# Output-projection matmuls issued one at a time inside the attention loop, instead of sixteen in one block

## What was changed

The block of sixteen projection matmuls becomes a feed: one matmul at every fourth step (kt = 2, 6, 10, ...), behind the V matmuls, so one tile takes two pairs. The order of the layernorm parts over the pairs is moved to fit.

```diff
+        tfeed = {"ti": None, "ec": 0, "c": 0}
+
+        def tfeed_pump():
+            ti = tfeed["ti"]
+            if ti is None:
+                return
+            ec, c = tfeed["ec"], tfeed["c"]
+            ch, it = ti // 4, ti % 4
+            if c == 0:
...
+                if ti > 0 or ec > 0:
+                    ph.wait("tensor", s_v,
+                            woc_chk[(ti, ec - 1) if ec > 0 else (ti - 1, EC - 1)])
+            ph.op("tensor", lambda e, c=c, it=it, ec=ec,
+                  st=(c == 0), sp=(c == CT - 1):
+                  e.matmul(ps_w3[:],
+                           at3_sb[:, c * 512 + it * 128: c * 512 + it * 128 + 128],
+                           wo_sb[:, c * D + ec * 512: c * D + ec * 512 + 512],
+                           start=st, stop=sp),
+                  inc=(s_t if c == CT - 1 else None))
+            if c == CT - 1:
+                wo_t[ti] = s_t.n
+                ph.wait("vector", s_t, wo_t[ti])
+                ph.op("vector", lambda e, ec=ec:
+                      e.tensor_copy(wo3_sb[:, ec * 512:(ec + 1) * 512], ps_w3[:]), inc=s_v)
+                woc_chk[(ti, ec)] = s_v.n
+                tfeed["c"] = 0
+                tfeed["ec"] = ec + 1
+                if ec == EC - 1:
+                    p3a_Av(ti)
+                    tfeed["ti"] = None
+            else:
+                tfeed["c"] = c + 1
+
+        def tfeed_flush():
+            while tfeed["ti"] is not None:
+                tfeed_pump()
+
+        def tfeed_start(ti):
+            tfeed_flush()
+            tfeed["ti"] = ti
+            tfeed["ec"] = 0
+            tfeed["c"] = 0
...
                                     if qc >= 2:
                                         p3a_Bs(e3)
                                         p3a_C(e3)
-                                    p3a_stepT(t0)
-                                elif pj in (2, 4, 6):
-                                    k = pj // 2 - 1
-                                    p3a_As(t0 + k)
-                                    p3a_Bv(t0 + k)
-                                elif pj in (3, 5, 7):
-                                    k = (pj - 3) // 2
-                                    p3a_Bs(t0 + k)
-                                    p3a_C(t0 + k)
-                                    if k < 2:
-                                        p3a_stepT(t0 + k + 1)
+                                    p3a_x3load(t0)
+                                    tfeed_start(t0)
+                                elif pj == 3:
+                                    p3a_As(t0)
+                                    p3a_Bv(t0)
+                                    p3a_x3load(t0 + 1)
+                                    tfeed_start(t0 + 1)
+                                elif pj == 4:
+                                    p3a_Bs(t0)
+                                    p3a_C(t0)
+                                elif pj == 5:
+                                    p3a_As(t0 + 1)
+                                    p3a_Bv(t0 + 1)
+                                    p3a_x3load(t0 + 2)
+                                    tfeed_start(t0 + 2)
+                                elif pj == 6:
+                                    p3a_Bs(t0 + 1)
+                                    p3a_C(t0 + 1)
+                                elif pj == 7:
+                                    p3a_As(t0 + 2)
+                                    p3a_Bv(t0 + 2)
...
+                    if NP >= 8 and kt % 4 == 2:
+                        tfeed_pump()
                     ph.wait("scalar", s_sct, sct_chk)
...
             if qc >= 1:
                 t3b = 4 * (qc - 1) + 3
+                if NP >= 8:
+                    tfeed_flush()
+                    p3a_Bs(t3b - 1)
+                    p3a_C(t3b - 1)
                 p3a_x3load(t3b)
                 p3a_T_ec(t3b, 0)
```

More of the change, by code:

```diff
@@ L736, in p3a_stepT @@
             p3a_Av(ti)
+        tfeed = {"ti": None, "ec": 0, "c": 0}
[6 more added lines that the diff above has]
+            if c == 0:
+                if ec == 0:
+                    ph.wait("tensor", d_at3[ch % 2], at3_chk[ch])
+                    ph.wait("tensor", d_wo, wo_loaded)
+                if ti > 0 or ec > 0:
[29 more added lines that the diff above has]
+            tfeed["c"] = 0
         NPH = NP // 2
```

## What the kernel has to compute

```
h   = layernorm(layernorm(x)) * gamma + beta
q, k, v = h @ Wq, h @ Wk, h @ Wv            # 16 heads of 64
w   = softmax(q @ k^T / 8)                   # 4096 x 4096 for each head
x   = x + layernorm((w @ v) @ Wo)            # (w @ v) @ Wo is what the change moves
xs  = x shifted by one token;  n = layernorm(x), mixed with layernorm(xs) by mu_r, mu_k
x   = x + layernorm(sigmoid(xr @ W_r^T) * (relu(xk @ W_k^T)^2 @ W_v^T))
```

## Where the time went without the edit

| what | value |
|---|---|
| time, median of 2 runs | 3708.48 us (3705.12 to 3711.84) |
| profiled execution, its own time | 3709.93 us |
| its span, slowest core | 3708.4 us (other cores 3680.0 to 3699.8) |
| TensorE matmul busy | 2945.4 us, 79% |
| ScalarE busy | 2480.0 us, 67% |
| VectorE busy | 1318.7 us, 36% |
| granted TensorE clock, mean by core | 0.919 to 0.932 |

### Profiler output for the unedited kernel

The page is one execution under the profiler, slowest core; times in us unless marked ns, Lnnn a source line. Parts: engine busy times, 40 slices in busy tenths (PEclk is TensorE's granted clock), DMA queues, the critical chain, the costliest instruction groups (busy, mean ns, idle before and its releaser), DMA issues.

```text
span 3708.4 us, 38316 instructions; the slowest of 8 cores (3680.0 to 3708.4 us)
## 1 busy us (share of the span) xinstructions
PE 2945.4 (79%) x12322; PEld 922.5 (25%) x12322; DVE 1318.7 (36%) x1826; ACT 2480.0 (67%) x2803; POOL 107.7 (3%) x201
## 2 busy tenths in 40 slices
PE   0199998988888888889888888898988860776665
PEld 0034442222222222222222222222222210322222
DVE  3544442221422332332232233223224242455454
ACT  3422228998898888989789888888888840323324
POOL 1000000000000000000000000000000001000000
PEclk9599999999999999999999999899999975988887
DMA  8511111000001001000100100100010027133431
GB/s 196 173 29 46 46 35 36 11 5 26 30 18 34 28 24 36 23 24 21 40 30 18 35 27 23 36 23 23 22 40 25 18 71 130 45 69 57 97 74 68
DMA packets 138462, 168.22 MB, mean 45 GB/s; under 512 B 77840, under 2 KB 102416, under 8 KB 138272
## 3 DMA queue, kind: packets, MB, share of 16 engines
q1 hardware_dynamic: 110976, 92.31, 10.4%
q0 software_dynamic: 22688, 65.07, 6.6%
q10 hardware_dynamic: 4608, 8.39, 0.6%
HBM read 96.49 MB, written 67.14 MB: 44 GB/s over the span
## 4 chain that ended last, share of the span: by engine, by line
PE 59%; DVE 19%; issue 6%; SPq 4%; ACT 4%; DMA 3%; DVEq 2%; ACTq 1%; POOL 0%; POOLq 0%
PE ps_o L854 24%; PE ps_sc L788 16%; DVE stage L911 10%; PE ps_sc L423 6%; SPq L1058 4%; PE ps_w L631 3%; PE ps_sc L467 3%; PE ps_bcj L922 2%; DVEq L44 2%; PE ps_o L881 2%; ACT exp_sb L866 1%; DMA wk_sb<-wk 1%; DVE stage L893 1%; DVE xrT_sb L1089 1%; DMA xnT_sb<-xn_h 1%
## 5 line engine op out<-in xcount | busy, mean ns | idle before, releaser
L866 ACT ACTIVATE exp_sb<-ps_sc,bias_cols 128x1024 bf16<-128x1024 f32 x2048 | 2085.0, 1164 | 297.6 <-PE ps_sc L788 279.6
L854 PE MATMUL ps_o<-exp_sb,v_sb 128*65 128x512 bf16 x3840 | 1226.5, 402 | 17.9 <-DVE stage L893 17.9
L788 PE MATMUL ps_sc<-qtc_sb,kT_sb 64*128 64x512 bf16 x4096 | 823.1, 392 | 141.3 <-ACT exp_sb L866 40.2
L893 DVE COPY stage<-ps_o 65x512 f32<-65x512 f32 x128 | 82.2, 682 | 1440.8 <-PE ps_o L881 1440.8
L788 PEld LDWEIGHTS ps_sc<-qtc_sb,kT_sb 64*128 64x128 bf16 x4096 | 243.0, 93 | 1071.3 <-issue 1071.3
L854 PEld LDWEIGHTS ps_o<-exp_sb,v_sb 128*65 128x65 bf16 x3840 | 275.3, 111 | 495.4 <-issue 490.9
L911 DVE RECIPROCAL stage<-stage 1x512 f32<-1x512 f32 x112 | 367.1, 3315 | 5.4 <-issue 0.4
L1117 PE MATMUL ps_wo<-wrt_sb,xrT_sb 128*128 128x512 bf16 x512 | 139.5, 436 | 145.5 <-DVE xkT_sb L1098 83.6
L631 PE MATMUL ps_w<-wo_sb,at_sb 128*128 128x512 bf16 x512 | 150.8, 447 | 75.6 <-DVE wo_sb L639 67.8
L1179 PE MATMUL ps_wo<-wvt_sb,kact_sb 128*128 128x512 bf16 x512 | 127.8, 414 | 91.7 <-DVE gg_sb L1209 79.3
L435 ACT ACTIVATE qstage<-ps_sc,bqk_sb 128x512 bf16<-128x512 f32 x64 | 44.0, 687 | 218.3 <-PE ps_sc L423 218.3
(11 more groups left out here) (115 smaller groups left out, 1609.6 us busy)
## 6 DMA issues: line engine op xcount, KB each, us to landing
x_sb<-x SPq DMA_DIRECT2D x64, 512.0 KB, 4.7
x_h<-x1r_sb POOLq DMA_DIRECT2D x32, 512.0 KB, 2.9
x1c_sb<-x_h POOLq DMA_DIRECT2D x8, 2048.0 KB, 18.8
out<-ob_sb SPq DMA_DIRECT2D x8, 2048.0 KB, 11.7
xa_h<-xa_sb ACTq DMA_DIRECT2D x32, 256.0 KB, 4.8
qt_h<-qstage POOLq DMA_DIRECT2D x64, 128.0 KB, 2.2
qtc_sb<-qt_h SPq DMA_DIRECT2D x16, 512.0 KB, 4.2
attn_h<-attnb SPq DMA_DIRECT2D x128, 64.0 KB, 2.1
```

The lines of the kernel that those rows point to most:

```text
L788: e.matmul(ps_sc[:, (bp + r2) * 512:(bp + r2 + 1) * 512], kT_sb[lo:lo + 64, pj * S + kt * 128: pj * S + (kt + 1) * 128], qtc_sb[lo:lo + 64 ...
L854: e.matmul(ps_o[r2][0:65, :], v_sb[:, ktg * HW + hh * 65: ktg * HW + hh * 65 + 65], exp_sb[:, eo + r2 * 512: eo + r2 * 512 + 512], start=s ...
L866: e.activation(exp_sb[:, eo:eo + 1024], ps_sc[:, bp * 512:(bp + 2) * 512], AF.Exp, bias=bias_cols[:, pj:pj + 1], scale=0.125),
L893: e.tensor_copy(stage_sb[si][0:65, :], ps_o[r2][0:65, :]), inc=s_aev)
```

## A guess before measuring

ScalarE's exponentials were taken to set attention's pace. Per chunk 12 + 2 + 1 - 11 = +4 us, times seven chunks about +28 us, giving 3735 us, range 3695 to 3772.

## Timing with the edit

Slower: a run takes 0.59% more time than it did.

The changed kernel takes 3731.34 us (median of 33 runs), the kernel before 3705.45 us (median of 32 runs beside them). The ratio is 1.0059, 95% interval 1.0046 to 1.0072: slower by 0.6%, some 22 us. (In some executions the chip holds a die at a lower clock; the ratios leave those out, the two medians do not.) The profiled execution has a span of 3728.6 us on its slowest core, core 5, and 3702.7 to 3723.9 us on the others. Its page has nearly the numbers of before: TensorE matmul 2935.6 us (79%), ScalarE 2493.5 us (67%), VectorE 1320.3 us (35%); the mean granted clock by core is 0.900 to 0.913, where it was 0.919 to 0.932.

The account below looks back on a forecast made before the run.

Parts of the forecast that it names:

- two large terms: Per chunk in attention: 11 us given back by taking out three blocks, 12 us lost to three stalls on the statistics.
- The blocks' gaps: ScalarE's gaps around step 8 with a matmul block: 3.7 us each over a plain pair, 11 us a chunk given back.
- The plain gap: ScalarE's gap around step 8 without a block: 2.11 us plus up to four smaller gaps, together about 3 us.
- The stall on the statistics: ScalarE at step 8 of pairs 3, 5, 7: 6 us plus perhaps 1 us lower clock, 12 us a chunk net.
- The chain: From step 8's broadcast through VectorE's multiplies and the projection's copy to the statistics: about 5.1 us.
- A fed matmul in the low clock: Fed matmul at step 10 meets the low clock: 0.4 us in each of six pairs, 2 us a chunk lost.
- The normalization moved to the chunk's end: The last normalization (0.8 us) moves to the chunk's end: 1 us a chunk lost in the sum.
- two small costs: Per chunk: 2 us for fed matmuls at step 10 in the low clock, 1 us for the last normalization's move.
- The opposite outcome: Statistics ready before step 8, or stall hides the plain gap: 11 us won in seven chunks, 3631 us; over 2% faster 0.06.

## Afterwards

### Why the prediction was right, and which of its terms were off

The changed kernel is 0.59% slower (0.46 to 0.72%), about 22 us; predicted were 28 us, by the mechanism that the runs confirmed, but with its two large terms both too small. The main cause, shown by experiment: spreading the sixteen projection matmuls did take the burst away, but the same change put ScalarE's small activation that waits for the projection's statistics at step 8, exactly where the statistics are not ready, and ahead of an exponential. In the changed kernel ScalarE waits 5.8 us for them, 21 times, 121.2 us in all; with only that part moved eight steps later the kernel took 0.9734 times the time of the kernel before, and the seven chunks became 118.5 us shorter. What the feed saves is almost as much, and the two nearly cancel.

Point by point, in a chunk:

- **The blocks' gaps.** The prediction gave them 3.7 us each over a plain pair, 11 us a chunk. Mis-sized: ScalarE's wait for scores fell by 114.2 us in seven chunks, 16.3 us a chunk, and by 109.8 us, 15.7 us a chunk, with the waiting part late, where no stall stands in place of a gap. In ScalarE's timelines on core 1, its idle time ahead of the exponentials around step 8 (steps 5 to 20), averaged over the seven chunks, shows where: that of pairs 1, 3 and 5 goes from 19.5 us a chunk before to 6.0 us with the feed and the waiting part late; the four later pairs without a block (2, 4, 6 and 7) also lose less, 6.8 us against 8.8 us. So two things of the prediction were off. The plain gap was taken as 3 us from one place, and its average is 2.2 us, which makes a block cost 4.3 us more than a plain pair. And the prediction left the plain pairs as they were. Why they got shorter was not isolated; the mean granted clock in the chunks, 0.95 against 0.97, goes the same way.
- **The stall on the statistics.** Forecast as 6 us and about 1 us of lower clock behind it, 4 us over the plain gap, 12 us a chunk. The chain was read rightly, from the broadcast through multiplies, copy and statistics: it took 5.5 us at the place looked at, against about 5.1 us (its five terms add up to 5.0). The stall as a whole was sized rightly too: the idle time around step 8 of pairs 3, 5 and 7 averages 7.3 us in the changed kernel, 5.8 us of it the wait for the statistics. Inside it two errors offset each other: the 6 us counted 0.5 us of ScalarE's own work, which both kernels do, and left out that ScalarE begins to wait 0.7 us before the broadcast starts. What failed is what was taken off: 3 us for a plain gap, where these same pairs have 1.9 us with the waiting part late. That is 5.3 us each; over the whole seven chunks the late placement gave 5.6 us for each of the 21 stalls (118.5 us), 16.9 us a chunk.
- **A fed matmul in the low clock.** Forecast 2 us a chunk; with the 42 matmuls of step 10 left out the seven chunks got 9.8 us shorter, 1.4 us each, in one profiled execution. Of the 336 fed matmuls 252 others were left out by themselves, and that gave nothing; the prediction had no term for them.
- **The normalization moved to the chunk's end.** Forecast 1 us. With the waiting part late, putting it back brought the idle time ahead of a chunk's first exponential from 8.78 to 8.57 us, mean of six chunks. In the changed kernel this idle time is 9.18 us, against 8.58 us before, but 0.4 us of that went with the waiting part alone. So about 0.2 us is shown to be the normalization's.

Directly measured, with the waiting part late the seven chunks are 97.4 us shorter than in the kernel before: the feed saves 13.9 us a chunk, its two small costs already paid. The stall takes 16.9 us, and 3.0 us a chunk are lost, 21.1 us in seven. Forecast were 8 us saved net of the small costs and 12 us lost. Both were 5 to 6 us a chunk too small, and the errors nearly cancelled. That the direction and the mechanism came out is the prediction's merit; that the total came within 7 us is luck.

The opposite outcome that the prediction named, 3631 us if the blocks' saving came through without the stall, is what the late placement shows in fact: 3600 to 3615 us, below it, since the saving was larger than thought.

### What to carry to other kernels

When work is spread out so that it ends later, move what waits for it as well. ScalarE runs in program order, and here a 0.3 us instruction with a late input held everything behind it for 5.8 us on average, 21 times. Follow the input back over every engine's order: here the projection was finished at step 6, but its copy on VectorE stood behind multiplies that could only start after step 8. A stage whose gap disappears should also be checked for the wait that the new order brings, in the timeline of the engine that sets the pace, since busy shares don't show it: ScalarE's was 67% before and after.

### What the runs showed that was not expected

- The granted clock can fall to half after a short wait of TensorE. In the kernel before, behind step 8 with 1.06 us of idle time, it went to 0.50 in one pair (the two lines below) and stayed at 1.00 in another, the one with a block behind it. With the waiting part late it stayed at 1.00 at one place after 1.21 us of idle time; in the changed kernel it fell after 1.20 us. What decides between them was not found.

```profile
1120.97 1.34 PE L922 MATMUL ps_bcj<-stage,ones128f 1*64 1x512 f32 x4 [1.06 <-DVE stage L911]
...
1123.00:1125.00 2.00, 2.00 (x7) 0.40 (x6) 1.58 (x3) 1.05 (x1) 0.00 (x0) 0.50 0.00 0
```

- The pace of attention has room on TensorE: at full clock it takes about 0.88 us a step when it catches up (score matmuls at 1040.09 and, two steps on, 1041.84 us in the timeline before) against 1.02 us for ScalarE (eight exponentials in 8.15 us). Four steps leave it some 0.5 us, and a fed matmul takes about 0.2 us of that: its step is 1.09 us long (score matmuls at 1041.75 and 1042.84 us in the changed kernel). This fits that leaving out 252 of them gained nothing.
